# Order of the first loads, and the place of one ScalarE sum, in a two-layer graph kernel

**Profiler page.** The page is one execution under the profiler, slowest core; times in us unless marked ns, Lnnn a source line. Parts: engine busy times, 40 slices in busy tenths (PEclk is TensorE's granted clock), DMA queues, the critical chain, the costliest instruction groups (busy, mean ns, idle before and its releaser), DMA issues.

```text
span 1862.5 us, 26217 instructions
## 1 busy us (share of the span) xinstructions
PE 1797.4 (97%) x8331; PEld 820.0 (44%) x8331; DVE 1451.8 (78%) x2461; ACT 1048.5 (56%) x1600; POOL 791.2 (42%) x648
## 2 busy tenths in 40 slices
PE   3877999999999999999999999999999999999999
PEld 1333444444444444444444444444444444444444
DVE  7988988887877878887887878877887787877342
ACT  5877665656646456564655646456564556646231
POOL 2255244543536435253443535435253443536141
PEclk9998999999999999999999999999999999999999
DMA  6987944646454572654646364462654546454301
GB/s 203 218 172 171 223 127 115 158 97 167 111 137 134 127 181 59 163 148 107 160 110 158 109 142 131 124 181 59 160 152 106 161 97 166 112 141 122 78 23 46
DMA packets 379635, 249.33 MB, mean 134 GB/s; under 512 B 313040, under 2 KB 313040, under 8 KB 379472
## 3 DMA queue, kind: packets, MB, share of 16 engines
q1 hardware_dynamic: 379472, 247.27, 52.8%
HBM read 138.15 MB, written 33.55 MB: 92 GB/s over the span
## 4 chain that ended last, share of the span: by engine, by line
PE 83%; DVE 5%; issue 3%; ACT 2%; POOL 2%; SPq 2%; DMA 1%; DVEq 0%; POOLq 0%; ACTq 0%
PE sums L1054 60%; PE sums L1060 11%; PE sums L1066 11%; DVE stats_of L1006 1%; SPq L621 1%; POOL h_lo L691 1%; SPq L598 1%; PE s_rows L1024 1%; POOL x L684 1%; DVE elu L935 1%; POOL x L697 0%; DVE gT_lo L930 0%; DVE shift L878 0%; DVE probs L974 0%; DVE rows_lo L953 0%
## 5 line engine op out<-in xcount | busy, mean ns | idle before, releaser
L1054 PE MATMUL sums<-PT,h_hi 128*128 128x512 f16 x1792 | 533.0, 379 | 0.2
L1054 PE MATMUL sums<-PT,h_lo 128*128 128x512 f16 x896 | 339.6, 379 | 0.0
L703 POOL TENSOR_TENSOR h_lo<-h,h_hi 128x512 f16<-128x512 f32 x128 | 169.2, 1322 | 395.7 <-ACT h_hi L812 395.6
L684 POOL TENSOR_TENSOR x<-x,elu 128x512 f32<-128x512 f32 x124 | 164.6, 1331 | 364.5 <-DVE elu L937 190.6
L1054 PEld LDWEIGHTS sums<-PT,h_hi 128*128 128x128 f16 x1792 | 174.8, 98 | 212.7 <-issue 2.0
L1060 PE MATMUL sums<-adjT_hi,h_hi 128*128 128x512 f16 x1024 | 244.1, 380 | 13.3 <-POOL h_lo L691 10.9
L1066 PE MATMUL sums<-adjT_hi,h_lo 128*128 128x512 f16 x1024 | 243.9, 380 | 0.0
L691 POOL TENSOR_TENSOR h_lo<-h,h_hi 128x512 f16<-128x512 f32 x128 | 165.5, 1296 | 119.0 <-ACT h_hi L797 119.0
L1054 PE MATMUL sums<-w_hi,yT_hi 128*128 128x512 f16 x512 | 194.0, 379 | 0.0
L1054 PE MATMUL sums<-w_lo,yT_hi 128*128 128x512 f16 x512 | 194.0, 379 | 0.0
L1054 PE MATMUL sums<-w_hi,yT_lo 128*128 128x512 f16 x512 | 194.0, 379 | 0.0
(11 more groups left out here) (131 smaller groups left out, 2908.2 us busy)
## 6 DMA issues: line engine op xcount, KB each, us to landing
adj_in<-in_adj_dram SPq DMA_DIRECT2D x128, 512.0 KB, 4.1
x<-in_x_dram SPq DMA_DIRECT2D x124, 256.0 KB, 3.2
out_dram<-x SPq DMA_DIRECT2D x124, 256.0 KB, 2.5
x_in<-in_x_dram SPq DMA_DIRECT2D x120, 256.0 KB, 3.6
h_hi<-in_adj_dram SPq DMA_DIRECT2D x4, 512.0 KB, 4.9
PT<-rows_hi SPq DMA_TRANSPOSE x128, 3.5
PT<-rows_lo SPq DMA_TRANSPOSE x128, 3.3
h_lo<-in_adj_dram SPq DMA_DIRECT2D x4, 512.0 KB, 5.7
```

The source lines that it names most:

```text
L684: pool.tensor_tensor(x1_of(b, n), x1_of(b, n), elu[:, n % 2, :], ALU.add).then_inc(x1_ready, 1)
L703: pool.tensor_tensor(h0_lo[:, b.parity, n, :], h0_of(b, n), h0_hi[:, b.parity, n, :], ALU.subtract)\
L1054: last = pe.matmul(bank, stationary, moving, start=(j == 0), stop=(j == len(pairs) - 1))
```

**Old kernel.**

| what | value |
|---|---|
| time, median of 3 runs | 1860.45 us (1859.78 to 1862.21) |
| the profiled execution, its own time | 1864.37 us |
| its span in the profile | 1862.5 us |
| TensorE (PE) busy | 1797.4 us, 97% |
| VectorE (DVE) busy | 1451.8 us, 78% |
| ScalarE (ACT) busy | 1048.5 us, 56% |
| GpSimd (POOL) busy | 791.2 us, 42% |
| share of the chain that ended last: PE, DVE, ACT | 83%, 5%, 2% |

**Task.**

```python
def L0(h, W, a, beta, mask):
    h = einsum('bnc,cf->bnf', h, W)
    s1, s2 = h @ a[:F], h @ a[F:]
    e = leaky_relu(s1[:, :, None] + s2[:, None, :], 0.2) * mask
    return elu(softmax(e, axis=2) @ h + beta * h)
def L1(h, adj, weight, bias):
    return (adj @ h) @ weight + bias
h = maximum(layernorm(x), 0); x = x + L0(h, W, a, beta, adj)
h = maximum(layernorm(x), 0); x = x + L1(h, adj, weight, bias)
```

**Change tried.** Five entries of the slot lists are different. SyncE issues the fourth quarter of W right behind the third, the load of the second weight (1 MB) behind all quarters of W and all eight tiles of batch 0, and the first strip of the adjacency matrix (LOAD_STAGE) behind the first two tiles of batch 1. On ScalarE the second weight's sum of absolute values moves from slot 90 to slot 200: from ahead of the first relu (slots 120, 127, 144, 194) to behind the fourth, and just ahead of the first adjacency sum (201) and the third fp16 copy (213).

```diff
-LOAD_W = [8, 24, 28, 45]
-LOAD_W2 = [33]
+LOAD_W = [8, 24, 28, 29]
+LOAD_W2 = [69]
...
-SUM_W = [69, 90]
+SUM_W = [69, 200]
...
-LOAD_STAGE = [54, 353, 597, 642, 975, 1004, 1033, 1038]
+LOAD_STAGE = [80, 353, 597, 642, 975, 1004, 1033, 1038]
```

**Effect.** Run time stayed within half a per cent, down by 0.15%.

| what | before | after |
|---|---|---|
| time, median of 22 runs each | 1861.42 us (1859.13 to 1863.74) | 1858.03 us (1856.85 to 1860.61) |
| ratio | | 0.9985, 95% interval 0.9979 to 0.9991 |
| the same pair on another occasion, medians of 21 and 11 runs | 1861.33 us | 1858.77 us, ratio 0.9981, interval 0.9972 to 0.9990 |
| the profiled execution, its own time and its span | 1864.37 us, 1862.5 us | 1858.93 us, 1857.1 us |

The change is worth 0.15% to 0.19%, about 3 us.

The account below looks back on a forecast made before the run. VectorE was taken to set the pace where the change acts: 1860.45 - 3.3 = 1857.2 us, nothing for the moved sum, a little leak, so 1857.4 us expected, between 1854.2 and 1861.2 us.

Parts of the forecast that it names:

- VectorE sets the pace, so an early wait removed moves everything behind it: VectorE, busy 18.43 of 20 us from 20 to 40 us: an early wait removed moves everything behind while it stays full.
- a leak behind it: Transposes and adjacency loads, 100 us before TensorE takes over: a little of the saving leaks away, 1857.2 to 1857.4 us.
- The saving is the whole wait, 3.27 us: VectorE's dot products of W with a: the quarter lands before VectorE is ready at 11.9 us, saving all 3.27 us.
- The last quarter of W lands at about 11.5 us, since 1.05 MB at 288 GB/s take 3.6 us: First loads: with the second weight's 1 MB out of the way, W's fourth quarter lands at about 11.5 us, not 15.17.
- Only W's quarter counts: VectorE's start: implied by counting only the 3.27 us wait for W's fourth quarter, with no other load named as a wait.
- The move of the sum is worth nothing: ScalarE: moving the second weight's sum frees the relus by 1.5 us more, worth nothing since VectorE can't use earlier relus.
- The other side, copies and transposes held back by the sum and the late strip of the adjacency matrix: Tiles 2 and 3: held-back copies and transposes delay first products, shift lost, 1 to 2 us added, about 1862 us; slower 0.11.

**Why the prediction was right.**

The main cause of the 3 us: VectorE, which sets the pace of the first 100 us, no longer waits 3.27 us for the last quarter of W, since 1 MB of a weight that is needed later was loaded ahead of it. The forecast was 3.0 us less; the medians give 3.4 us (1861.42 - 1858.03), the ratio 0.9985 gives 2.8 us.

- **VectorE sets the pace, so an early wait removed moves everything behind it.** Right, and shown in both directions. From 15.2 to 100 us VectorE is busy for 80.85 of 84.80 us in the kernel before and waits nowhere longer than 0.4 us. With the load of the vector a, the first that VectorE's dot products need, put off so that VectorE waits 5.9 us longer at the start, TensorE's first adjacency product came 5.6 us later and the kernel took 6.4 us more than the change (1865.19 against 1858.77 us). But VectorE doesn't carry the shift all the way; the prediction allowed 0.2 us for a leak behind it and named no wait there. Its low part of the first adjacency strip (yT_lo) starts 1.94 us earlier in the kernel after (99.60 against 101.54 us); behind it the chain that ended last runs through SyncE's transposes of the adjacency strips and their landing to ScalarE. In the kernel before (start us, us, what; the chain enters yT_lo at 101.62 us):

```profile
101.62 1.18 DVE yT_lo L912
102.82 1.23 SPq L598
...
117.82 6.08 DMA adjT_lo<-yT_lo
123.98 1.15 ACT yT_hi L735 x2
```

From the start of VectorE's low part of W (w_lo) to the first adjacency product, eight traces took between 123.80 and 128.25 us. That the first adjacency product came 2.55 us earlier, just as w_lo did by 2.54 us, is therefore in part luck, and a shift of 2 us can't be followed to the end in a single trace: with a smaller delay of a, w_lo came 2.1 us late and yT_lo 1.3 us late, yet the first adjacency product at 151.14 us against 151.37 us in the change, while the median lost 2.5 us (1860.57 against 1858.03 us, on different occasions; 2.0 us by their ratios to the kernel before, 0.9996 and 0.9985). The large delay and the medians show that the shift reaches the end.
- **The saving is the whole wait, 3.27 us.** Right for the wait, a little high for the sum. The wait is gone, but in the profiled execution w_lo starts 2.54 us earlier: a landed 0.68 us later, tile 3 of x (the fourth 128 nodes of the first batch) cost a new wait of 0.26 us, and 0.50 us came back where a one-element operation of VectorE was held up beside GpSimd for less time (0.57 instead of 1.07 us). These terms give 2.83 us. Counted from the start of one operation to the start of the next, the removed wait is worth 3.12 us and the new one 0.35 us, which brings the sum to 2.59 us. In a second trace of the change a landed earlier and nothing waited for tile 3: there w_lo is 3.32 us earlier (27.78 - 24.46). Whether the later a belongs to the change isn't settled: VectorE's dot products started at 8.11 and 8.43 us with the old loads, and at 8.35 to 9.32 us with the new.
- **The last quarter of W lands at about 11.5 us, since 1.05 MB at 288 GB/s take 3.6 us.** It had landed by 11.41 us, but by two errors that cancel. 1.31 MB left its way, not 1.05: tile 3 was ahead of it too, issued at 5.70 us and the quarter at 6.40 us. And the 288 GB/s was a mean over 20 us with an idle start and slower stretches; 1.31 MB in 3.76 us (15.17 - 11.41) is about 349 GB/s, and 326 GB/s with the second trace of the change, where W had landed by 11.15 us. The issues in the kernel before:

```profile
5.70 0.65 SPq L633 DMA_DIRECT2D x<-in_x_dram  x1
6.40 0.53 SPq L583 DMA_DIRECT2D h_hi<-in_L_gnn_W_dram  x1
```

- **Only W's quarter counts.** This was implied, and it fell short. With the second weight behind W but still ahead of tile 3, VectorE waited 2.59 us for tile 3 instead, and the kernel took 0.9995 of the time before. The gain needs the weight behind tile 3 as well, whose statistics VectorE needs for the first relu.
- **The move of the sum is worth nothing.** Right alone: with the old loads and the sum moved the kernel took 0.9995 (0.9986 to 1.0004) of the time before, and VectorE's first dot product on a relu tile came only 0.2 us earlier. But a step was missing: the second weight now lands near 19 us, and a sum left in front of the relus would wait for it. With the new loads alone that wait was 4.05 us, the relus came at 21.15 us, VectorE waited 2.96 us for what stood behind them, and the kernel took 0.9996 of the time before. So the move brings nothing itself and is what lets the loads bring anything.
- **The other side, copies and transposes held back by the sum and the late strip of the adjacency matrix.** It didn't come about: ScalarE's sum over the strip starts right behind the moved sum, with no wait for the strip, and TensorE's first product is released by VectorE's w_lo. The margin is small: TensorE's last small product before it had waited for the moved sum, and TensorE then stood ready 0.39 us before w_lo released it.

Two cautions. The three kernels with one part of the change undone (the loads, the sum, or the weight's place behind tile 3) have intervals of some 0.09% either way. Their times say that most of the gain is lost, their traces where; that exactly none is left isn't shown. And of the four entries that the diff changes (four, not five) the later place of the adjacency strip was never undone by itself: it is not enough for the gain, which was lost in two kernels that kept it, but whether the gain needs it isn't shown.

**What to carry to other kernels.**

Order the first loads by when the engine that sets the pace at the start takes them in, and look at everything that it takes in, not at the one wait that the profile names: the next load in the queue becomes the next wait. A load that is put off takes its consumers with it, so an operation on another engine that waits for it has to move behind the work that others are waiting for. Where a gain is smaller than the scatter of single executions, read it in the trace soon after its cause, and prove that it reaches the end by a wait several times as large.

**What the runs showed of the hardware.**

The small load of a costs more than its size. With a (two broadcast loads of 256 KB) taken from ahead of the last three quarters of W, ScalarE had all of W at 8.30 and 7.86 us, against 11.15 to 12.03 us in four traces with a ahead: 2.9 to 4.2 us for 0.52 MB, where 1.31 MB of plain rows cost 3.76 us. Some of it may be the issue of a, which kept SyncE for 0.91 us ahead of W's issues. In the kernel with a right behind W, the DMA engines moved 181 GB/s between 8 and 11 us, about from W's landing (8.30 us) to that of a (11.23 us), and 391 GB/s in the 3 us behind that. Why was not tried.

A VectorE operation of one element a partition took 1.07 us beside GpSimd and 0.16 us alone. Timelines of the kernel before and then of the kernel after, where an operation of the same form ahead of it took 0.57 us:

```profile
22.64 2.29 POOL L703 TENSOR_TENSOR h_lo<-h,h_hi 128x512 f16<-128x512 f32 x2 [4.06 <-ACT h_hi L812]
...
23.87 1.07 DVE L870 TENSOR_TENSOR scale<-part,pow 128x1 f32<-128x1 f32 x1
```
```profile
19.11 2.26 POOL L703 TENSOR_TENSOR h_lo<-h,h_hi 128x512 f16<-128x512 f32 x2 [2.62 <-ACT h_hi L812]
...
19.70 0.57 DVE L849 TENSOR_TENSOR scale<-part,inv 128x1 f32<-128x1 f32 x1
...
22.19 0.16 DVE L870 TENSOR_TENSOR scale<-part,pow 128x1 f32<-128x1 f32 x1
```

The operation of 1.07 us ends at 24.94 us, with GpSimd's second subtraction (22.64 + 2.29 = 24.93). The Trainium skill, page "SBUF — State Buffer", section "SBUF: two separate sides", says that a VectorE operation with two SBUF inputs and a GpSimd operation that reads SBUF share a pair of ports, and that the one that starts first holds it for the whole instruction and locks the other out. The trace agrees: 1.07 us of an operation that needs 0.16.
